# A mixture-of-experts router rebuilt as a three-step pipeline, with its weight preparation and its loads rearranged

## The edit

The weight preparation keeps no laid-out copies of the mask rows in DRAM: it stores the mask rows as one table in three stores, and the parts of the low-rank weights once instead of twice. Each group's load then places them with 16 DMAs of its own in addition to two for the down weights, after the tiles have been zeroed once. The router's logits are computed with tokens on the partitions, the group sums by one matmul with a grouped one-hot matrix, and the soft weights are transposed once and split after the transpose. A block's router work now spreads over steps b, b+1 and b+2, some copies move from VectorE to ScalarE, and the order of the sync queue is changed.

```diff
 (weight preparation, sync queue)
-            for e in range(EX):
-                k8, lo = slice(e * EK, (e + 1) * EK), e // 2 * P + (1 - e % 2) * KR
-                cols = slice(e % 2 * QN, (e % 2 + 1) * QN)
-                for tile, at in ((muh, 0), (muh, EK), (mul, 32)):
-                    rows = slice(lo + at, lo + at + EK)
-                    sp.dma_start(c.dram["q2"][rows, cols], tile[k8, 0:QN].bitcast(F32)).then_inc(stored, 16)
-                    dst = c.dram["ma"][rows, :].rearrange("k (s j n) -> k s j n", s=2, j=2)[:, :, e % 2, :]
-                    sp.dma_start(dst, tile[k8, QN:MQ].bitcast(F32).rearrange("k (s n) -> k s n", s=2))\
-                        .then_inc(stored, 16)
-            sp.wait_ge(stored, 16 * (5 + 6 * EX))
+            rows = c.dram["mu_rows"].rearrange("(e a k) n -> a e k n", a=3, k=EK)
+            sp.wait_ge(mu_high, 4)
+            sp.dma_start(rows[0], muh[:, :].bitcast(F32)).then_inc(stored, 16)
+            sp.dma_start(rows[1], muh[:, :].bitcast(F32)).then_inc(stored, 16)
+            sp.wait_ge(mu_low, 4)
+            sp.dma_start(rows[2], mul[:, :].bitcast(F32)).then_inc(stored, 16)
+            sp.wait_ge(stored, 16 * 9)
 (expert layer, sync queue: load_weights)
-                for tile, name in ((ma, "ma"), (q1, "q1"), (q2, "q2"), (qdh, "qdh"), (qdl, "qdl")):
-                    sp.dma_start(tile[w][:, :].bitcast(F32), c.dram[name][(g - 1) * P:g * P, :])\
-                        .then_inc(w_loaded[w], 16)
+                rows, top, bottom = slice((g - 1) * P, g * P), slice(0, KR), slice(KR, 2 * KR)
+                for tile, name in ((qdh, "qdh"), (qdl, "qdl")):
+                    sp.dma_start(tile[w][:, :].bitcast(F32), c.dram[name][rows, :]).then_inc(w_loaded[w], 16)
+                for j in range(2):
+                    e = 2 * (g - 1) + j
+                    own, cols = slice(j * KR, (j + 1) * KR), slice(j * QN, (j + 1) * QN)
+                    qrows = slice(e * KR, (e + 1) * KR)
+                    for half in (top, bottom):
+                        sp.dma_start(q1[w][half, cols].bitcast(F32), c.dram["qh"][qrows, :]).then_inc(w_loaded[w], 16)
+                    sp.dma_start(q2[w][own, cols].bitcast(F32), c.dram["ql"][qrows, :]).then_inc(w_loaded[w], 16)
+                    lo, mu = (1 - j) * KR, c.dram["mu_rows"][e * 3 * EK:(e + 1) * 3 * EK, :]
+                    for dst, src in ((slice(lo, lo + 2 * EK), slice(0, 2 * EK)),
+                                     (slice(lo + 32, lo + 32 + EK), slice(2 * EK, 3 * EK))):
+                        sp.dma_start(q2[w][dst, cols].bitcast(F32), mu[src, 0:QN]).then_inc(w_loaded[w], 16)
+                        sp.dma_start(ma[w][dst, :].bitcast(F32).rearrange("p (s j n) -> p s j n", s=2, j=2)[:, :, j, :],
+                                     mu[src, QN:MQ].rearrange("k (s n) -> k s n", s=2)).then_inc(w_loaded[w], 16)
 (sync queue: the order of the steps)
-                if 1 <= s <= NB:
-                    store_router(s - 1)
-                if 1 <= s < NB:
-                    load_soft(s - 1)
-                    if s == 1:
-                        load_scalar(0)
-                elif g > 0:
-                    if s > NB and s - 2 < NQ:
-                        load_soft(s - 2)
-                    if pair_no(s) + 1 < NQ:
-                        load_scalar(pair_no(s) + 1)
+                if g > 0 and pair_no(s) + 1 < NQ:
+                    load_scalar(pair_no(s) + 1)
+                if 0 <= s - 2 < NB:
+                    store_router(s - 2)
+                if 0 <= s - 2 < NQ:
+                    load_soft(s - 2)
+                if s == 2:
+                    load_scalar(0)
 (TensorE)
-            def logits_T(b):
...
-                for k in range(KD):
-                    for i, (ws, xs) in enumerate(((wrth, xh), (wrtl, xh), (wrth, xl))):
-                        last = nc.tensor.matmul(dl[:, :], ws[:, k, :], xs[:, b, k, :], start=(k == 0 and i == 0),
-                                                stop=(k == KD - 1 and i == 2))
-                last.then_inc(r_ps, 1)
-
             def logits(b):
-                pe.wait_ge(r_dve, r_dve_no[b, "logitsT"])
+                pe.wait_ge(dl_free, dl_turn["logits", b])
                 for i in range(BT):
-                    last = nc.tensor.transpose(dl[:, i * P:(i + 1) * P], rt[:, i * P:(i + 1) * P], c.ident[:, :])
+                    for k in range(KD):
+                        for t, (xs, ws) in enumerate(((xh, wrth), (xl, wrth), (xh, wrtl))):
+                            last = nc.tensor.matmul(dl[:, i * NE:(i + 1) * NE], xs[:, b, k, i * P:(i + 1) * P],
+                                                    ws[:, k, :], start=(k == 0 and t == 0),
+                                                    stop=(k == KD - 1 and t == 2))
                 last.then_inc(r_ps, 1)
+            def scalar_rows(b):
+                pe.wait_ge(dl_free, dl_turn["scalarT", b])
+                nc.tensor.matmul(dl[0:EX, :], c.grouped[:, :], rt[:, :], start=True, stop=True).then_inc(r_ps, 1)
+
             def transpose_soft(b):
-                pe.wait_ge(r_dve, r_dve_no[b, "split_low"])
-                pe.wait_ge(aux_free, aux_turn["split", b])
-                for i in range(BT):
-                    last = nc.tensor.matmul(aux[:, i * P:(i + 1) * P].bitcast(F32R),
-                                            tt[:, i, :, :].rearrange("p a n -> p (a n)"), identr[:, :],
-                                            is_transpose=True, start=True, stop=True)
-                last.then_inc(split_ps, 1)
+                pe.wait_ge(r_dve, r_dve_no[b, "soft"])
                 pe.wait_ge(aux_free, aux_turn["soft", b])
                 for i in range(BT):
-                    last = nc.tensor.transpose(aux[0:NE + EX, i * P:(i + 1) * P], ss[:, i, :], c.ident[:, :])
-                last.then_inc(split_ps, 1)
+                    last = nc.tensor.transpose(aux[0:NE, i * P:(i + 1) * P], ss[:, i, :], c.ident[:, :])
+                last.then_inc(soft_ps, 1)
 (VectorE: the order of a step)
                 hidden(s, 0)
                 hidden_low(s, 0)
-                if s > 0 and is_pair(s - 1):
+                if shared or not is_pair(s - 1):
+                    residual(s - 1)
+                else:
                     down_low(s - 1)
                     down_low_low(s - 1)
-                if routed is not None:
-                    read_dense_T(routed)
-                if g == 0 and b + 1 < NB:
+                if ahead:
                     x_low(b + 1, 0)
+                if shared:
+                    router_shift(b)
+                if third:
+                    router_soft(s - 2)
+                if shared:
+                    router_dense(b)
                 hidden(s, 1)
-                residual(s - 1)
+                if ahead:
+                    x_low(b + 1, 1)
+                if is_pair(s - 1):
+                    residual(s - 1)
                 hidden_low(s, 1)
-                if routed is not None:
-                    router_groups(routed)
-                if g == 0:
-                    read_logits_T(b)
-                    if b + 1 < NB:
-                        x_low(b + 1, 1)
-                if routed is not None:
-                    router_soft(routed)
-                if g == 0:
-                    router_shift(b)
+                if second:
+                    router_groups(s - 1)
+                if shared and b + 2 < NB:
+                    normalise(b + 2)
+                if shared and third:
+                    soft_low(s - 2)
                 hidden(s, 2)
```

More of the change, by code:

```diff
@@ L683, in expert_weights @@
         ps = [ctx.enter_context(nc.psum_tensor(f"e_ps{i}", [P, 512], F32)) for i in range(4)]
[L684 to L688, removed]
+        multiplied, picked, scaled, small = [sem(n) for n in (
+            "multiplied", "picked", "scaled", "small")]
+        high, low, mu_high, mu_low, stored = [sem(n) for n in (
+            "high", "low", "mu_high", "mu_low", "stored")]
         even, odd = c.e_pick[:, EX:EX + 1], c.e_pick[:, EX + 1:EX + 2]
@@ L701, in _ @@
         def _(sp):
-            sp.wait_ge(high, 6)
-            sp.dma_start(c.dram["q1"].rearrange("(q p) n -> p q n", p=P), q1[:, :, :].bitcast(F32)).then_inc(stored, 16)
-            sp.dma_start(c.dram["qdh"].rearrange("(q p) n -> p q n", p=P), qdh[:, :, :].bitcast(F32))\
-                .then_inc(stored, 16)
[L706 to L711, removed]
+            for sem, tiles in ((high, (("qh", qh), ("qdh", qdh))), (low, (("ql", ql), ("qdl", qdl)))):
+                for n, (name, tile) in enumerate(tiles):
+                    sp.wait_ge(sem, n + 1)
+                    sp.dma_start(c.dram[name].rearrange("(q p) n -> p q n", p=P), tile[:, :, :].bitcast(F32))\
+                        .then_inc(stored, 16)
+            sp.wait_ge(low, 3)
             for part, tile in enumerate((wrh, wrl)):
@@ L761, in _ @@
             pick(3)
[L762 to L767, removed]
```

(217 more changed lines are left out.)

126 lines of the change are left out of this document (44 added, 82 removed).

## The computation

```python
def _ffn(hidden_states, ...):                      # T = 2048 tokens, H = 256, E = 64, F = K = R = 8, TOPK = 6
    scores = softmax(x @ gate_weight.T)
    topk_w, topk_idx = top_k(scores, TOPK)
    w_dense = zeros((T, E)).at[arange(T)[:, None], topk_idx].add(topk_w)
    flat = w_dense[:, inv_mapping]                 # T x 8 x 8
    scalar = flat.sum(-1)                          # T x 8
    soft = softmax(where(flat == 0, -1e9, flat))   # over the 8 of a group
    def expert(...):                               # one of F = 8, w is its column of soft
        xe = x + w @ muW.T
        gate = silu(_fused_linear(xe, gW, gqa, gqb, gs, w))
        up = _fused_linear(xe, uW, uqa, uqb, us, w)
        return _fused_linear(gate * up, dW, dqa, dqb, ds, w)
    y = einsum('fth,tf->th', outs, scalar)
    sh = silu(x @ sh_gate_W.T) * (x @ sh_up_W.T) @ sh_down_W.T
    return y + sh

def _fused_linear(x, W, qa, qb, scale, w):
    a = einsum('th,krh->tkr', x, qa)
    b = einsum('tkr,khr->tkh', a, qb)
    return x @ W.T + scale * einsum('tkh,tk->th', b, w)
```

## The kernel as it stood

| | before |
|---|---|
| median of three runs | 2283.27 us |
| profiled execution | 2286.13 us |
| its span | 2284.3 us |
| TensorE (PE) busy | 2001.4 us, 88% |
| VectorE (DVE) busy | 1312.1 us, 57% |
| ScalarE (ACT) busy | 921.7 us, 40% |
| GpSimd (POOL) busy | 490.3 us, 21% |
| DMA | 105.73 MB, 54454 packets |

### Its profile

The page is one execution under the profiler, slowest core; times in us unless marked ns, Lnnn a source line. Parts: engine busy times, 40 slices in busy tenths (PEclk is TensorE's granted clock), DMA queues, the critical chain, the costliest instruction groups (busy, mean ns, idle before and its releaser), DMA issues. The chain is left out here.

```text
span 2284.3 us, 31756 instructions
## 1 busy us (share of the span) xinstructions
PE 2001.4 (88%) x11248; PEld 1485.1 (65%) x11248; DVE 1312.1 (57%) x2648; ACT 921.7 (40%) x1588; POOL 490.3 (21%) x511
## 2 busy tenths in 40 slices
PE   6989999998277799999969989899898777999998
PEld 3666666666065688888846555565565666888887
DVE  4666666665267455556455555545555664555554
ACT  2333333332143334343326546456366432434332
POOL 1222122221000010010045355354452000001010
PEclk9999999999678899999979989889899888999999
DMA  9300000000313412221010000000000134133121
GB/s 347 78 1 1 1 0 0 0 1 1 105 58 83 114 47 89 66 81 53 18 55 1 1 1 1 0 0 0 1 1 32 46 80 107 39 105 92 48 49 50
DMA packets 54454, 105.73 MB, mean 46 GB/s; under 512 B 7744, under 2 KB 23296, under 8 KB 53952
## 3 DMA queue, kind: packets, MB, share of 16 engines
q1 hardware_dynamic: 54336, 104.17, 15.5%
HBM read 85.48 MB, written 26.53 MB: 49 GB/s over the span
## 5 line engine op out<-in xcount | busy, mean ns | idle before, releaser
L2086 DVE TENSOR_REDUCE b_neg_max<-b_ps_scores 128x1 f32<-128x384 f32 (+3 forms) x512 | 231.5, 487 | 174.1 <-PE b_ps_scores L1841 169.9
L1654 POOL CAST f_low_rank_stack<-f_soft_stack 64x1024 fp32r<-64x1024 f32 x64 | 70.4, 1100 | 897.8 <-PE f_ps_up L1127 760.4
L2228 ACT ACTIVATE b_exp<-b_ps_by_keys 128x256 f32<-128x256 f32 (+3 forms) x512 | 215.1, 441 | 107.7 <-PE b_ps_by_keys L1877 101.2
L1875 PE MATMUL b_ps_by_keys<-b_q_stack_neg,b_k_stack_one 128*128 128x256 f32 (+3 forms) x512 | 203.5, 411 | 13.6 <-ACT b_exp L2228 8.7
L535 POOL TENSOR_TENSOR a_roped<-a_roped,a_rope_sin 128x512 f32<-128x512 f32 x80 | 123.6, 1545 | 414.2 <-DVE a_rope_sin L434 414.2
L1839 PE MATMUL b_ps_scores<-b_k_stack,b_q_stack_one 128*128 128x384 f32 (+3 forms) x512 | 203.1, 433 | 8.6 <-ACT b_q_stack_one L2205 8.6
L2021 POOL TENSOR_SCALAR b_k_stack_one<-b_k_stack,b_own_rows 128x512 fp32r<-128x512 f32 x128 | 198.0, 1563 | 0.6 <-PE b_ps_by_keys L1877 0.3
L1544 ACT ACTIVATE f_hidden_high<-f_gated 128x512 fp32r<-128x512 f32 (+1 forms) x120 | 75.8, 632 | 284.3 <-DVE f_gated L1304 163.9
L1544 ACT ACTIVATE f_low_rank_stack<-xT 64x1024 fp32r<-64x1024 f32 x128 | 135.0, 1055 | 65.8 <-DVE xT L1344 64.2
L306 PE MATMUL a_ps_proj<-xT,a_w_qkv 128*128 128x512 f32 x320 | 154.2, 606 | 4.6 <-DVE a_rope_sin L434 4.4
L1875 PEld LDWEIGHTS b_ps_by_keys<-b_q_stack_neg,b_k_stack_one 128*128 128x128 f32 x512 | 104.1, 205 | 69.4 <-issue 36.2
(11 more groups left out here) (257 smaller groups left out, 4910.7 us busy)
## 6 DMA issues: line engine op xcount, KB each, us to landing
f_scalar_rows<-scalars SPq DMA_DIRECT2D x64, 256.0 KB
soft_rows<-f_soft_scalarT SPq DMA_DIRECT2D x8, 1024.0 KB
f_soft_rows<-soft_rows SPq DMA_DIRECT2D x32, 256.0 KB, 3.2
f_scalar_rows<-scalars SPq DMA_DIRECT2D x64, 96.0 KB, 2.5
w_copy<-in_w1p SPq DMA_DIRECT2D x1, 4800.0 KB, 27.0
e_first_layer<-in_w SPq DMA_DIRECT2D x1, 3840.0 KB, 39.1
f_w_low<-w_copy SPq DMA_DIRECT2D x4, 960.0 KB, 5.0
w_low<-w_copy SPq DMA_DIRECT2D x4, 960.0 KB, 4.9
```

The source lines that it names most:

```text
L1875: nc.tensor.matmul(bank[:, 0:N], kz[:, par, h, kj * P:(kj + 1) * P], qn[:, par, kj * P:S], start=True, stop=False, skip_group_check=True)
L2086: nc.vector.reduce_max(nmax[:, qi, h:h + 1], s_ps[u % NSB][:, 0:(qi + 1) * P], AX, negate=True)\
L2228: nc.scalar.activation(ex[:, kj % 2, h, 0:S - kj * P], p_ps[u % NPB][:, 0:S - kj * P], ACT.Exp)\
```

## A guess before measuring

TensorE, at 88% of the span, was taken to bound the kernel. Preparation -34, router waits -49, router matmuls +16, loads and group sums +1 summed to -66 us, so about 2217 us, between 2188 and 2248 us.

## Timing with the edit

Faster: a run takes 4.4% less time than it did.

| | before | after |
|---|---|---|
| median | 2286.14 us (4 runs) | 2186.80 us (2181.42 to 2187.82, 4 runs) |
| ratio, 95% interval | 1 | 0.956 (0.954 to 0.959) |
| span of the profiled execution | 2284.3 us | 2185.6 us |
| PE busy | 2001.4 us, 88% | 1989.2 us, 91% |
| mean granted PE clock | 0.941 | 0.961 |

A forecast was written before the change was run, and what follows sets the result against it.

The forecast's parts named there:

- The preparation: One-time weight preparation: three mask stores replace 48, the expert stage's first matmul comes at 597.5 us, 34 us saved.
- The idle time of the router's steps: Both expert layers: TensorE's waits for the soft transposes (14.0 us) and late scalar rows (10.6 us) go, 49 us together.
- the term for TensorE's busy time: Router matmuls in four steps a layer: shorter, more numerous, 278 ns each; 8 us a layer, 16 us in all added.
- the group sums and loads: Each group's 18 loads instead of 5, ahead of the scalar rows, and small group-sum matmuls may cost 1 us more.
- The way to a slower end: Eight shared steps: TensorE waits 12 us each for VectorE's dense router part, 96 us, about 2313 us; chance of slower 0.04.

## Review

### Why the prediction was wrong

The main cause of the measured outcome, 99 us less, is that TensorE stands idle less, and that in the router's steps its clock falls less often with it. With the preparation and the group loads changed alone the kernel took 36 us less. The six steps in which the router runs took 357.5 us in both layers before and 284.8 us after; 54.8 us of that is idle time and 18.1 us is busy time, at a granted clock that rose from 0.85 to 0.95 and 0.96. The attention took 10 us back.

- **The preparation was right.** 34 us were forecast for three mask stores in place of 48, with the first expert matmul at 597.5 us. It started at 595.8 us, TensorE's idle time there fell from 46.2 to 11.1 us, and with the preparation and the loads changed alone the kernel took 2248.9 us against 2285.3 us.
- **The idle time of the router's steps was about right, in part by luck.** 49 us were forecast, from the waits for the soft transposes and for the late scalar rows. These two measured 47.6 us over both layers and are gone. With the scalar rows requested earlier as the only change, the kernel took 25.2 us less, where their two waits are 10.6 and 9.1 us long. But 54.8 us of idle time went, as two things that the forecast left out nearly cancel: some 24 us of shorter waits went as well (in the first layer 4.7 us for the normalised x and 3.3 us for the residual, among others), and the new wait for the shared PSUM bank came, 17 us in both layers.
- **The step that failed is the term for TensorE's busy time.** It put 16 us on the time for the 24 short logits matmuls in each of the router's steps, 1 us on the group sums and loads, and nothing on the clock. The measured busy time fell by 18.1 us instead, 35.1 us from the forecast. Together with 5.8 us of idle time and 1.7 us of preparation beyond the forecast, less the 10.0 us that the attention took back, this makes up the 32.7 us between the forecast gain of 66 us and the 98.7 us of the two spans.
  - The work itself was wrongly priced, but not far off in sum. A short matmul was priced by its busy time, 0.278 us. Back to back they start 0.111 us apart, so 24 take 2.7 us, where six wide ones at 0.232 us and the four transposes (0.35 us) took 1.7 us at the full clock: about 0.9 us more in a step, 7 us in all. The group sums hold TensorE for 0.95 us a block, 8 us in all, and the transposes of the split soft weights, 0.46 us a block, are gone, 4 us in all. By these rows the new router adds about 11 us of TensorE's time (an estimate). The loads were counted as 18 in place of 5 and are 18 in place of 7; with them and the preparation alone changed, no cost of theirs could be seen.
  - The clock was put at nothing, and that turned the sign of the term. With four waits of 4.2 us put back into each layer of the new kernel, the idle time rose by 33.5 us and the busy time of the same matmuls by 12.4 us, and the kernel took 43.3 us more. Behind such a wait the wide matmuls start 0.43 us apart, not 0.23 us, for some 3 us or more. With the scalar rows alone requested earlier, the step that had waited for them ran at a granted clock of 1.00 in both layers, where it had 0.86 and 0.90, and its busy time fell from 25.3 and 24.7 us to 23.2 us.
  - An estimate of what the clock gave back is 18 + 11 = 29 us. At 0.37 us for each microsecond of wait, as the waits put back cost, the 54.8 us of idle time account for 20 us of it. The rest is not isolated; between two executions the busy time of five steps with the same matmuls differed by 7 us.
  - The Trainium skill says in "TensorE: Matmul & The Clock Gate", section "A second HAM failure mode: psum-queue depth-cycling", that short idle moments between groups of matmuls can make the clock swing between its two levels, at a cost beyond the idle time. By that rule the removed waits should have been priced above their length; the traces agree, with 1.37 us for each microsecond of wait put back, or 1.29 us by the medians.
- **The way to a slower end did not come about.** The prediction named one: VectorE does the dense part of the router ahead of the second hidden chunk now, and TensorE might wait 12 us for it in each of the eight steps of the shared expert. From the first gate activation of these steps on, no wait of TensorE in them is above 0.9 us in either layer; the longest new one is 6.5 us, once in a layer, in the step behind them.
- **Not foreseen and not settled: the attention.** From the first gate activation of the last step of the first layer to that of the second layer's first step, with as many TensorE instructions, the kernel before took 650.3 us and the kernel after 660.3 us. The profiled executions of the four experiments range from 649.8 to 664.1 us. The two experiments on the kernel before took 649.8 and 652.8 us, and the two on the kernel after 656.5 and 664.1 us. From 35 us after its beginning on, the mean granted clock was 0.92 before and 0.91 after, and PE's busy time was 542.2 against 549.3 us. No experiment isolates why its clock comes out lower behind the new router.

What each remaining part of the router brings (the wider pipeline, the token-major logits, the soft weights split after one transpose) was not measured by itself. By the distances of the starts the short form of the logits is no gain for TensorE of itself, and doubling its matmuls cost 35.5 us; no run put the wide form back.

### What to carry to other kernels

Price a wait of TensorE above its length where the records show the clock at its lower level behind such waits: here by a fifth (one late request taken away) to a third (eight waits put back). Price a row of short matmuls by the distance of their starts and not by their mean busy time, and look at the granted clock behind them too. Where a wait for a small set of rows holds a whole step, look first at what stands ahead of its request in the queue: one reordered request was worth 25 us here.

### What the runs showed of the hardware that was not expected

The clock can fall while TensorE is busy. In a row of 48 back-to-back matmuls of 64 columns, each with its own weight load, behind a wait of only 0.5 us, the distance of the starts went from 0.111 to 0.213 us at the 42nd, and the 12 wide matmuls behind the row ran 0.43 us apart, at a granted clock of 0.50. With rows of 48 the clock fell in or right behind the row in eight steps of eight, with rows of 24, in the changed kernel, in none of eight. No run tells which property of the longer row does it.

A 64-column matmul with its own 128x128 weights takes 0.111 us at the full clock where one of 512 columns takes 0.232 us: an eighth of the columns at half the time. The Trainium skill says in "TensorE: Matmul & The Clock Gate", section "Back-to-back issue gap", that the distance in a stream of weight loads and matmuls is set by both; this row agrees.
